# A new prologue for a two-layer CIN kernel: three loaded field tiles and a product of two of them instead of four, and the rest term of two blocks in plain float32

## The edit

Layer 0 now takes its pairs from fields chosen so that three tiles are loaded beside `x4`, and the fourth product, `rot` 3, is `rot` 0 times `rot` 1: VectorE makes it for blocks 0 and 1, GpSimd in an instruction of its own (`cross`) for each later block, ahead of the low part that ends the block before. The rest of blocks 0 and 1 is contracted natively in float32 from `xa` itself; its weights arrive laid out with zeros as one 128 x 512 array, so the eight copies into `wr` are gone, and the first rest is loaded and multiplied in two halves. Block 3 is contracted natively as well. Transfers, squares, fields, relu and rest of the first blocks are put in another order.

```diff
-NATIVE0 = 3
+NATIVE0 = 4
+FIELDS = (0, 1), (8, 2), (9, 2)
...
             def load(n, past):
...
+                for j in range(2):
+                    load_rot(n, j, past, s_first_rot_in if n == 0 else s_rot_in[n % 2])
                 load_x4(n, past)
-                for j in range(4):
-                    load_rot(n, j, past, s_first_rot_in if n == 0 and j < 2 else s_rot_in[n % 2])
+                load_rot(n, 2, past, s_rot_in[n % 2])
...
             load(0, 0)
...
-            load_fields(0, 0)
-            sp.dma_start(za[:, 0].rearrange("p k c -> p (k c)"), w1_tiles).then_inc(s_w1_in, 16)
             load(1, 0)
...
-            put_wr()
-            copy_rest(0, 0)
-            load_rest(1, 0)
-            load_fields(1, 0)
...
                 if 0 <= n <= LAST:
                     copy_y0(n, past)
                 if n == 0:
+                    load_fields(0, 0, (1,))
+                    load_fields(1, 0)
                     load(2, 0)
+                if n == 1:
+                    copy_rest(0, 0)
+                    load(3, 0)
+                    load_rest(1, 0)
+                if b == 1:
+                    load_rest(2, 0)
+                    copy_rest(1, 0)
-                if 3 <= m + 2 <= LAST:
+                if 4 <= m + 2 <= LAST:
                     load(m + 2, past)
...
+            def cross(m, past):
+                pool.wait_ge(s_rot_in[m % 2], rot_landed(m, past))
+                nc.gpsimd.tensor_tensor(rot[:, m % 2, 3], rot[:, m % 2, 0], rot[:, m % 2, 1],
+                                        ALU.mult).then_inc(s_cross, 1)
+
             def square(m, past):
                 pool.wait_ge(s_x4_in[m % 2], landed(1, m, past))
-                pool.wait_ge(s_rot_in[m % 2], rot_landed(m, past))
-                nc.gpsimd.tensor_tensor(rot[:, m % 2], x4[:, m % 2, :].unsqueeze(1).broadcast_to([P, 4, C]),
-                                        rot[:, m % 2], ALU.mult).then_inc(s_sq, 1)
+                pool.wait_ge(s_cross, sq_done(m, past))
+                nc.gpsimd.tensor_tensor(rot[:, m % 2, 0:3], x4[:, m % 2, :].unsqueeze(1).broadcast_to([P, 3, C]),
+                                        rot[:, m % 2, 0:3], ALU.mult).then_inc(s_sq, 1)
...
             def iteration(b, past):
                 m = b + SQ_AHEAD
+                if SQUARES_DVE <= m <= LAST:
+                    cross(m, past)
                 if b >= 1:
                     low_a(b - 1, 3, past)
                 if SQUARES_DVE <= m <= LAST:
                     square(m, past)
                 if b >= 0:
                     low_a(b, 1, past)
+                if b in (0, 1):
+                    (rest, rest_low)[b](1, 0)
...
+            load_first_rest(0, s_first_xa_in)
+            act.dma_start(za[:, 0].rearrange("p k c -> p (k c)"), w1_tiles).then_inc(s_w1_in, 16)
+            load_first_rest(1, s_xa_in)
...
             act.wait_ge(s_wr_sum, 1)
-            nc.scalar.activation(wr_high[:, :], rs[:, :], ACT.Copy).then_inc(s_wr_high, 1)
-            rest_high(0, 0)
+            nc.scalar.activation(wr[:, :, :], rs[:, :, :], ACT.Copy).then_inc(s_wr_high, 1)
+            fields(0, 0, 0)
+            relu0(0, 0)
...
             def rest_terms(n, past):
                 if n < 2:
-                    pe.wait_ge(s_wr_put[n], 64)
+                    pe.wait_ge(s_wr_sum, 1)
+                    pe.wait_ge(s_rest, 2)
+                    nc.tensor.matmul(y0_of(n), rs[0:F, n, :], xa[0:F, :], start=False, stop=True).then_inc(s_y0, 1)
+                    return
+                if n == 2:
+                    pe.wait_ge(s_wr_low, 2)
```

More of the change, by code:

```diff
@@ L34, with cin_kernel @@
 FIRST, BODY, TRIPS = 3, 8, 6
-def cin_kernel(nc: bass.Bass, x_rows, w0_near, w0_far, w1_tiles, b0, b1, out):
+def cin_kernel(nc: bass.Bass, x_rows, w0_near, w0_far, w_rest, w1_tiles, b0, b1, out):
     N = x_rows.shape[1]
@@ L52, in cin_kernel @@
         NS = len(SPLIT_TILES)
-        w0s, rs = sb("w0s", [P, 4, P]), sb("rs", [P, P])
+        w0s, rs = sb("w0s", [P, 4, P]), sb("rs", [P, 2, P])
         w0h, w0l = sb("w0h", [P, 4, P], F32R), sb("w0l", [P, 4, P], F32R)
@@ L57, in cin_kernel @@
         wr = sb("wr", [P, 2, P], F32R)
-        wr_high, wr_low = sb("wr_high", [P, P], F32R), sb("wr_low", [P, P], F32R)
         bias0, bias1 = sb("bias0", [P, 1]), sb("bias1", [P, 1])
@@ L90, in cin_kernel @@
         w0b = za[:, 1, 1, :].rearrange("p (j o) -> p j o", j=4)
-        ra, rb = za[:, 1, 2, 0:P], za[:, 1, 2, P:2 * P]
+        rest_raw = za[:, 1, 2, :].rearrange("p (s k o) -> p s k o", s=2, k=2)
         s_w0_in, s_wr_in, s_w1_in, s_b_in = sem("s_w0_in"), sem("s_wr_in"), sem("s_w1_in"), sem("s_b_in")
-        s_zeros, s_warm_zero = sem("s_zeros"), sem("s_warm_zero")
+        s_warm_zero = sem("s_warm_zero")
         s_w0_sum, s_w0_high, s_w0_low = sem("s_w0_sum"), sem("s_w0_high"), sem("s_w0_low")
-        s_wr_sum, s_wr_high, s_wr_low, s_wr_put = sem("s_wr_sum"), sem("s_wr_high"), sem("s_wr_low"), [sem("s_wr_put0"), sem("s_wr_put1")]
+        s_wr_sum, s_wr_high, s_wr_low = sem("s_wr_sum"), sem("s_wr_high"), sem("s_wr_low")
         s_w1_high, s_w1_low, s_w1_whole = sem("s_w1_high"), sem("s_w1_low"), sem("s_w1_whole")
@@ L101, in cin_kernel @@
         s_hid_in = [sem("s_hid_in0"), sem("s_hid_in1")]
-        s_xbs_in = [sem("s_xbs_in0"), sem("s_xbs_in1")]
-        s_xa_in = sem("s_xa_in")
+        s_first_xbs_in, s_xbs_in = sem("s_first_xbs_in"), [sem("s_xbs_in0"), sem("s_xbs_in1")]
+        s_first_xa_in, s_xa_in = sem("s_first_xa_in"), sem("s_xa_in")
         s_eo_in = [sem(f"s_eo_in{i}") for i in range(4)]
         s_first_squares = sem("s_first_squares")
-        s_sq, s_sqh, s_sql = sem("s_sq"), sem("s_sqh"), sem("s_sql")
+        s_cross, s_sq, s_sqh, s_sql = sem("s_cross"), sem("s_sq"), sem("s_sqh"), sem("s_sql")
         s_rest, s_rh, s_rl = sem("s_rest"), sem("s_rh"), sem("s_rl")
@@ L134, in rot_landed, with xbs_landed @@
         def rot_landed(n, past):
-            return landed(4, n, past) - 32 * (n % 2 == 0)
+            return landed(3, n, past) - 32 * (n % 2 == 0)
+        def xbs_landed(n, past):
+            return landed(UNITS, n, past) - 32 * (n % 2 == 0)
         def eo_landed(n, past):
@@ L172, in load_x4 @@
             def load_x4(n, past):
-                rows = bass.AP(x_rows.tensor, x_rows.offset, [[N, F], [0, KK], [1, N]])
+                rows = bass.AP(x_rows.tensor, x_rows.offset + 15 * N, [[N, F], [0, KK], [1, N]])
                 sp.dma_start(x4[:, n % 2, :], rows[:, :, cols_of(n, past)]).then_inc(s_x4_in[n % 2], 16)
             def load_rot(n, j, past, s_in):
-                rows = bass.AP(x_rows.tensor, x_rows.offset + KK * j * N, [[N, F], [N, KK], [1, N]])
+                first, step = FIELDS[j]
+                rows = bass.AP(x_rows.tensor, x_rows.offset + first * N, [[N, F], [step * N, KK], [1, N]])
                 sp.dma_start(rot[:, n % 2, j, :], rows[:, :, cols_of(n, past)]).then_inc(s_in, 16)
@@ L185, in load, with load_fields @@
                         sp.wait_ge(s_sql, sql_done(n - 2, past))
+                for j in range(2):
+                    load_rot(n, j, past, s_first_rot_in if n == 0 else s_rot_in[n % 2])
                 load_x4(n, past)
-                for j in range(4):
-                    load_rot(n, j, past, s_first_rot_in if n == 0 and j < 2 else s_rot_in[n % 2])
-            def load_fields(n, past):
+                load_rot(n, 2, past, s_rot_in[n % 2])
+            def load_fields(n, past, pairs=(0, 1)):
                 if n >= 2:
                     sp.wait_ge(s_xb, fields_done(n - 2, 1, past))
-                for v in range(UNITS):
+                for v in range(2 * pairs[0], 2 * pairs[-1] + 2):
                     rows = bass.AP(x_rows.tensor, x_rows.offset + G * v * N, [[0, H], [N, G], [1, N]])
-                    sp.dma_start(xbs[:, n % 2, v, :], rows[:, :, cols_of(n, past)]).then_inc(s_xbs_in[n % 2], 16)
+                    s_in = s_first_xbs_in if n == 0 and v < 2 else s_xbs_in[n % 2]
+                    sp.dma_start(xbs[:, n % 2, v, :], rows[:, :, cols_of(n, past)]).then_inc(s_in, 16)
             def load_rest(g, past):
-                if g >= 1:
-                    sp.wait_ge(s_rl, GROUP * g + past)
+                sp.wait_ge(s_rl, GROUP * g + past)
+                if g == 1:
+                    sp.wait_ge(s_y0, 2)
                 for to, row in ((xa, 0), (xm, 16)):
@@ L206, in copy_rest @@
             def copy_rest(g, past):
-                if g < 1 or g == GROUPS - 1:
+                if g == 0 or g == GROUPS - 1:
                     sp.wait_ge(s_rl, GROUP * (g + 1))
@@ L223, in _ @@
             load(0, 0)
-            for raw, w in ((ra, w0_near), (rb, w0_far)):
-                rows = bass.AP(w.tensor, w.offset + 512 * P, [[0, KK], [P, F], [1, P]])
-                sp.dma_start(raw, rows).then_inc(s_wr_in, 16)
+            load_fields(0, 0, (0,))
             sp.dma_start(bias0[:, :], b0).then_inc(s_b_in, 16)
```

(108 more changed lines are left out.)

## The program it belongs to

```python
hidden = x                                                    # layer 0: 32 x 32 products, layer 1: 64 x 32
for i, (w, b) in enumerate(zip(weights, biases)):
    z = jnp.einsum('bhd,bfd->bhfd', hidden, x).reshape(B, hidden.shape[1] * F, D)
    y = jax.nn.relu(jnp.einsum('bcd,oc->bod', z, w) + b[None, :, None])
    if i != n_layers - 1:
        hidden, direct = y[:, :64, :], y[:, 64:, :]
    else:
        direct = y
    finals.append(direct)
return jnp.concatenate(finals, axis=1).sum(-1)                # sum over the 64 dims
```

## The kernel as it stood

| what | value |
|---|---|
| the three timed runs | 1000.1, 993.88, 995.5 us |
| profiled execution | 994.56 us, span 992.8 us |
| granted TensorE clock, mean | 0.99 |
| TensorE busy | 956.9 us (96%) |
| VectorE busy | 915.5 us (92%) |
| GpSimd busy | 908.7 us (92%) |
| ScalarE busy | 831.8 us (84%) |
| 0 to 15 us, TensorE busy | 10.78 us of 15.00 |
| 15 to 30 us, TensorE busy | 3.94 us of 15.00 |
| 30 to 45 us, TensorE busy | 7.52 us of 15.00 |
| 500 to 560 us, TensorE and GpSimd busy | 60.00 us each of 60.00 |
| DMA moved | 233.47 MB, mean 235 GB/s |

### Its profile

The page is one execution under the profiler, slowest core; times in us unless marked ns, Lnnn a source line. Parts: engine busy times, 40 slices in busy tenths (PEclk is TensorE's granted clock), DMA queues, the critical chain, the costliest instruction groups (busy, mean ns, idle before and its releaser), DMA issues.

```text
span 992.8 us, 14653 instructions
## 1 busy us (share of the span) xinstructions
PE 956.9 (96%) x3648; PEld 687.2 (69%) x3648; DVE 915.5 (92%) x594; ACT 831.8 (84%) x1811; POOL 908.7 (92%) x287
## 2 busy tenths in 40 slices
PE   4599999999999999999999999999999999999998
PEld 1366777767777677776777677776777777777775
DVE  2679999989999899999999899998999999999997
ACT  2488888989988899888998898898898988988874
POOL 1499999999999899998999899998999999999932
PEclk8799999999999999999999999999999999999999
DMA  9889888879889798988979888897978979887750
GB/s 259 246 233 291 242 237 261 256 199 284 233 235 264 214 253 252 253 227 241 256 219 275 233 230 257 236 247 237 257 223 254 259 219 262 256 230 222 211 132 11
DMA packets 129777, 233.47 MB, mean 235 GB/s; under 512 B 15352, under 2 KB 16760, under 8 KB 129592
## 3 DMA queue, kind: packets, MB, share of 16 engines
q1 hardware_dynamic: 128344, 231.86, 83.4%
q10 hardware_dynamic: 1376, 1.05, 0.4%
HBM read 161.09 MB, written 0.39 MB: 163 GB/s over the span
## 4 chain that ended last, share of the span: by engine, by line
PE 83%; ACT 3%; POOL 3%; DMA 3%; issue 3%; SPq 2%; DVE 2%; ACTq 0%; POOLq 0%; DVEq 0%
PE y L559 21%; PE y L573 19%; PE y L542 11%; PE y L580 10%; PE y L566 10%; PE y L545 5%; PE y L586 5%; DMA rot<-x_rows 2%; PE y L516 1%; POOL rot L287 1%; ACT unused L368 1%; POOL al L296 1%; ACT bh L383 1%; DMA eo<-rl 1%; DVE zb L482 1%
## 5 line engine op out<-in xcount | busy, mean ns | idle before, releaser
L296 POOL TENSOR_TENSOR al<-za,ah 128x1024 fp32r<-128x1024 f32 x128 | 306.9, 2397 | 41.0 <-ACT ah L389 41.0
L487 DVE TENSOR_TENSOR bl<-zb,bh 128x1024 fp32r<-128x1024 f32 x256 | 300.4, 1215 | 30.8 <-ACT bh L383 30.5
L482 DVE TENSOR_TENSOR zb<-xb,hid 128x2048 f32<-128x2048 f32 x128 | 294.3, 2300 | 20.9 <-DMA hid<-y0r 7.8
L287 POOL TENSOR_TENSOR rot<-x,rot 128x2048 f32<-128x2048 f32 x62 | 286.9, 4627 | 10.8 <-DMA rot<-x_rows 10.8
L482 DVE TENSOR_TENSOR za<-xb,hid 128x2048 f32<-128x2048 f32 x128 | 291.9, 2280 | 0.0
L292 POOL TENSOR_TENSOR sql<-rot,sqh 128x2048 fp32r<-128x2048 f32 x61 | 283.9, 4654 | 0.2
L383 ACT ACTIVATE bh<-zb 128x1024 fp32r<-128x1024 f32 x256 | 246.3, 1013 | 24.4 <-PE y L566 12.6
L573 PE MATMUL y<-za,w1n 128*128 128x512 f32 x512 | 240.6, 592 | 0.0
L559 PE MATMUL y<-bh,w1h 128*128 128x512 f32 x512 | 202.2, 395 | 13.6 <-ACT bh L383 13.4
L559 PE MATMUL y<-bh,w1l 128*128 128x512 f32 x512 | 201.6, 394 | 0.0
L354 ACT ACTIVATE sqh<-rot 128x1024 fp32r<-128x1024 f32 x122 | 122.5, 1053 | 49.0 <-POOL rot L287 48.5
(11 more groups left out here) (39 smaller groups left out, 892.2 us busy)
## 6 DMA issues: line engine op xcount, KB each, us to landing
rot<-x_rows SPq DMA_DIRECT2D x256, 256.0 KB, 4.1
xbs<-x_rows SPq DMA_DIRECT2D x256, 256.0 KB, 5.0
hid<-y0r SPq DMA_DIRECT2D x256, 256.0 KB, 4.2
x<-x_rows SPq DMA_DIRECT2D x64, 256.0 KB, 4.3
eo<-rl SPq DMA_DIRECT2D x32, 128.0 KB, 5.7
xa<-x_rows SPq DMA_DIRECT2D x30, 128.0 KB, 4.7
xm<-x_rows SPq DMA_DIRECT2D x30, 128.0 KB, 4.7
za<-w_tiles SPq DMA_DIRECT2D x1, 1024.0 KB, 11.5
```

The source lines that it names most:

```text
L287: nc.gpsimd.tensor_tensor(rot[:, m % 2], x4[:, m % 2, :].unsqueeze(1).broadcast_to([P, 4, C]), rot[:, m % 2], ALU.mult).then_inc(s_sq, 1)
L296: nc.gpsimd.tensor_tensor(al[:, v // 2], za[:, v // 2, 2:4], ah[:, v // 2], ALU.subtract).then_inc(s_al, 1)
L482: nc.vector.tensor_tensor(to, fields, hid8[:, b % 2], ALU.mult).then_inc(s_m, 1)
L487: nc.vector.tensor_tensor(bl[:, v // 2, k], zb[:, k], bh[:, v // 2, k], ALU.subtract).then_inc(s_bl, 1)
```

## Forecast, written ahead of the run

It took TensorE's waits for data to bound the start, and TensorE with GpSimd the middle. Layer 1 10 us earlier, less 2 and 0.6 us, left about 7.5 us; with 0.5 us charged, 988 us, range 981 to 997 us.

## Timing with the edit

Change in run time: +0.86%.

The changed kernel takes 1004.85 us, the median of four runs (1004.22 to 1006.84), against 995.52 us before, the median of four runs too: 1.0086 times the time before (95% interval 1.0062 to 1.011), 9.3 us slower. The profiled execution has a span of 1002.4 us against 992.8 us.

A forecast was written before the change was run, and what follows sets the result against it.

The forecast's parts named there:

- The step that failed first: Start of the run: block 3 contracted natively was charged 0.6 us, taken off the gain.
- The second step that failed: Middle of the run: GpSimd's extra instruction costs 0.15 to 0.2 us, GpSimd needs about 14.7 us a block; 0.5 us charged in all.
- Layer 1 was forecast to begin 10 us earlier: Start: layer 1 begins near 31 us instead of 41.17 us, after part of the earlier rest matmul's gain comes back.
- late squares: Start: GpSimd must square blocks 2 and 3 before the first low part, and block 3's loads wait; 2 us taken off.
- The first rest matmul: Start, block 0: without the eight copies and the copy of `rl` it runs at about 14 us, 13.5 us earlier.
- fewer transfers win nothing in the middle: Middle: fewer loaded tiles gain nothing, as TensorE does not wait for them.
- The named way to slower: Middle: GpSimd sets the pace, `cross` ahead of the low part costs TensorE 0.25 us in 60 blocks, 15 us; 1003 us.
- the class that had 0.63: Whole kernel: time within 1% of before, chance 0.63; faster by over 1% had 0.30, slower by over 1% 0.07.

## Looking back

### Why the prediction was wrong

Two words are used below as in the kernel: the "rest" is the fifth product of a block, formed for four blocks at a time, and a "low part" is what GpSimd leaves of a product when its float32r copy is taken away; TensorE needs it to end a block.

**The main cause.** The changed kernel is 9.3 us slower mostly because the load of block 5 is held until TensorE has contracted block 3 natively, in a program where other work now stands behind that load. SyncE issues nothing from 54.3 to 68.69 us. With nothing changed but a tile of its own for block 3, so that the load need not wait, the kernel took 995.94 us for 1004.85 us: 8.9 us (8.2 us if each is set against the kernel before that was timed beside it).

**The hold needs the new order to hurt.** The kernel before with block 3 made native took 995.68 us, no loss. There the low part of GpSimd and the loads of the rest stand ahead of the work that the held load delays, and SyncE reaches the load so late that it is held for 3 us and not for 14. In the changed kernel both stand behind it, so that a load which leaves only 2.55 us later than in the kernel before (68.69 for 66.14 us) made TensorE wait 3.88 us for a low part, with a lower granted clock behind it (0.68 from 80 to 85 us). With GpSimd's extra product put behind the low part, TensorE's wait moved from the low part (3.88 us) to the copy of the rest (4.03 us), and the time fell only to 1002.62 us.

**The step that failed first.** The sum put block 3's native contraction at 0.6 us. That it also changes who frees the loaded tile was not followed: a wait for TensorE in place of a wait for GpSimd, in a queue that issues in order. The term was 8.9 us. The forecast did see that the loads of block 3 would come late, which cost a 4.88 us wait of TensorE at block 0 (0.86 us before), but stopped there.

**The second step that failed.** The middle of the run was charged 0.5 us in all. It lost 4.26 us from block 10 to block 50. The rates were forecast well: GpSimd was put at 14.7 us a block, TensorE at 14.66 us and unchanged, and by the rows two blocks in four take GpSimd 14.01 us and the two with rest work about 1.3 us more. What was missed is the place, more than the cost, of GpSimd's extra product. A kernel with five loads and no extra instruction lost 1.41 us there, one with the product behind the low part 1.52 us, one with it ahead 4.40 us, all with block 3's own tile; and the kernel before, with its squares split and one part ahead, lost 2.93 us. So about 2.9 us are the place in these blocks. It is not worth that much over the run: with the product behind, TensorE waits for low parts after the loop instead and loses 1.24 us from block 50 to block 63, where the kernel with it ahead loses nothing. The time with the own tile went from 995.94 to 994.66 us, 1.3 us. The other 1.4 us of the middle go with a wait of TensorE at the loop's edge that is 0.3 us longer. What in the changed program makes that wait longer, and why the product behind costs at the end of the run, stays open.

**What held.** Layer 1 was forecast to begin 10 us earlier and began 7.1 us earlier. The forecast took 2 us off for late squares and 0.6 us for block 3, which left 7.5 us; without the hold 4.1 us were left when block 0's relu began (58.82 us for 62.90 us), so 3 us came back there and not 2. The first rest matmul came at 16.97 us and not at 14 us. That fewer transfers win nothing in the middle held too: 16.7 MB less, and no block of the middle is shorter. The sum by what was measured: -4 us from the start, +8.9 us from the hold, +4.3 us from the middle, which makes +9.2 us. The forecast's own terms, 7.5 us gained and 0.5 us charged, make 988.5 us where it says 988.

**The named way to slower** put the kernel at 1003 us, with the product ahead of the low part holding TensorE back by 0.25 us in each block. The time was close by luck, the cause half right: that place costs about 0.6 us per eight blocks in the middle, and the larger loss sat in the first three blocks and came from the load. The measured 0.86% more fell in the class that had 0.63, within 1%, but at its slow end and outside the range. The chance of 0.07 for over 1% slower was small for a change that puts work on an engine which had no idle time from 500 to 560 us.

### What to carry to other kernels

When a block is handled in another way, look for which instruction now frees its buffer, and what stands behind the load that waits for it in the issuing queue: the price is that of everything behind it. On an engine that works in order, put an instruction that may wait for a transfer behind those whose data are there. A saturated engine's new instruction is not priced by its duration alone: here it adds 0.11 us to GpSimd's time for a block, and its place cost the run 2.9 us in 40 blocks. Count a better place over the whole run, as what it wins in one stretch can be lost in another.

### What was not expected of the hardware

In the start the products of GpSimd and VectorE held each other up. From the timelines of the changed kernel:

```profile
11.91 2.04 POOL L279 TENSOR_TENSOR xa<-xa,xm 64x512 f32<-64x512 f32 x1 [11.46 <-DMA xm<-x_rows]
17.99 1.26 POOL L281 TENSOR_TENSOR xa<-xa,xm 64x512 f32<-64x512 f32 x1 [4.04 <-DMA xm<-x_rows]
```

```profile
10.40 0.69 DVE L468 TENSOR_TENSOR rot<-rot 128x512 f32<-128x512 f32 x1 [8.99 <-DMA x<-x_rows]
...
11.61 1.22 DVE L473 TENSOR_TENSOR rot<-x,rot 128x1024 f32<-128x1024 f32 x1
12.75 1.75 DVE L477 TENSOR_TENSOR rot<-rot,x 128x512 f32<-128x512 f32 x1
```

A GpSimd product of this shape takes 1.26 us alone and 2.04 us when it starts inside VectorE's of 11.61 us; VectorE's product of 512 columns takes 0.69 us alone and 1.75 us when it starts inside GpSimd's. Each ends about its own time after the other's end: 12.83 and 1.26 make 14.09 us (13.95 measured), 13.95 and 0.69 make 14.64 us (14.50 measured). The Trainium skill, "SBUF — State Buffer", section "SBUF: two separate sides", says that of a VectorE operation with two SBUF inputs and a GpSimd operation that reads SBUF the one that starts first has a shared port pair for the whole instruction, and that the other "fully blocks". The trace agrees, with the sums above. The half product of 64 partitions also takes no less time than the whole one of 128 partitions: 1.26 us in the changed kernel (at 17.99 us), and 1.26 us for the whole in the kernel before (at 12.03 us).
